# Two-layer attention and mixture-of-experts block: 20 instead of 24 dense experts, and a later, deeper scatter

## The chip, the cores and the metric

One core of a Trainium2 chip. The metric is the time of one execution in device microseconds; less is better. A profiled execution is read for everything that concerns single instructions.

## The reference

`x` is 16 sequences of 128 tokens with 256 channels. Four blocks are applied one after the other, each as `x + block(layernorm(x))`: an attention with decay masks over a context, a mixture of 8 experts of which each token takes 2, an attention over channels, and a mixture of 64 small experts of which each token takes 6. The change concerns the last block alone:

```python
su = x_flat @ w_shared_up                      # 2048 tokens; a shared expert of width 64
y_s, g_s = jnp.split(su, 2, axis=-1)
shared = jax.nn.silu(g_s) * y_s @ w_shared_down
scores = jax.nn.sigmoid(x_flat @ w_gate)
_, topk_idx = jax.lax.top_k(scores, TOPK)      # TOPK = 6 of E = 64
w = jnp.take_along_axis(scores, topk_idx, axis=-1)
w = w / w.sum(-1, keepdims=True)
...                                            # at most CAP = 128 tokens for each expert, in token order
up = jnp.einsum('ecd,edh->ech', x_disp, w_up)  # 64 experts, 128 tokens, hidden width 32 twice
g_r, v_r = jnp.split(up, 2, axis=-1)
out_r = jnp.einsum('ech,ehd->ecd', jax.nn.silu(g_r) * v_r, w_down)
...                                            # each token adds up its 6 weighed rows
return (shared + routed)
```

## The kernel before

The last block treats its 64 experts in two ways.

The first `ND = 24` are dense: every token goes through them, and a weight that is zero where the token did not choose the expert takes the rest away. Four experts of width 32 fill the 128 partitions, so there are `GD = ND / 4 = 6` groups; the 2048 tokens are taken in `NB = 4` blocks of 512. That makes 24 dense steps, numbered `s = b * GD + g`. A step multiplies twice on TensorE (`d_up` for the gate half, 6 matmuls of 512 columns, then for the value half, 6 more; each product is made of three from a high and a low part, the helper `mm3`, lines 160 to 162), takes SiLU on ScalarE (line 1128), multiplies gate and value (`d_inner`, line 1695, the plan's "vmul") and then by the weights (`d_weigh`, line 1702, "wmul") on VectorE, and multiplies down on TensorE (`d_down`, line 2062). Lines 2058 add the shared expert at the first step of each block. `d_result` (line 1710) adds a finished block to the residual `x_res`.

The other `NS = 40` are gathered: POOL (GpSimd) gathers an expert's 128 token rows from DRAM (`gather1`, line 881, into one of `NX = 12` buffers), TensorE turns them (`s_turn`, 2071), multiplies up (`s_ups`, 2079) and down (`s_down`, 2087), and VectorE weighs the result rows into one of 4 buffers `ys1` (`s_weigh`, line 1725). POOL adds these rows by an accumulating scatter to one of two DRAM accumulators (`scatter1`, line 891). Expert `i` goes to accumulator `i % 2`, the last one to accumulator 0. Two scatters to the same accumulator are kept apart: `scatter1` waits until the previous one has landed (`s_st[a]`). `s_weigh` waits until the scatter that last read its buffer has landed.

All engines follow one written order, `plan()`, each taking its own part of it in order. After a few steps of preparation the plan runs through slots `i`. In slot `i` stand: the dense steps due by then, gather `i`, the turn of expert `i - 4` (`LAND = 4`), the up product of expert `i - 5`, the down product and weighing of expert `i - 7`, and scatter `i - 8`. `share` spreads the dense steps over the slots: none in the slots from `LAND` to `LEAD - 1`, two shares in a slot while gathers last, one after. `FIRST = 3` steps stand before the slots and `LAST = 4` after them. In the plan before, the last down product of a gathered expert is in slot 46 and four whole dense steps, 20 to 23, come after slot 47.

At the end SP loads the accumulators, number 1 first, in four parts each (line 775, `fin`), VectorE adds the parts to `x_res` (`z_sum`, line 1734; the plan's "sum", with the accumulator and the part), and SP stores each quarter of the result (line 780). VectorE's order before is: one sum of accumulator 1 after each of the dense steps 20 to 23, then parts 0 to 2 of accumulator 0, the result of the last block, and part 3 of accumulator 0.

Of the kernel before, what the change touches and what calls it, by code (L numbers as in the profile page):

```python
# [13 lines left out]
ALU = mybir.AluOpType  # L14
X = mybir.AxisListType.X

P = 128
B = 16
D = 256
# [20 lines left out]


Q = P // HID1
ND = 24
GD = ND // Q
NS = E1 - ND
NQ = NS // Q
TB = 4
NB = B // TB
# [5 lines left out]
NX = 12  # L54
NR = 4
LAND = 4
HOTS = 2
HALF = HB * TOP1 // HOTS
NG = 4
FIRST = 3  # L60
LAST = 4


YG = 4
# [117 lines left out]
def build(nc, x, ctx, Wh, wg, wo, gamma, beta, wgate0, w1, w3, w2, wgate1, wsu, wsd, wup, wdown, decay, out):  # L182
# [21 lines left out]
    x3_rows = nc.dram_tensor("x3_rows", [(B + 1) * P, RW], F32, kind="Internal").ap()  # L204
    wt_rows = nc.dram_tensor("wt_rows", [ND, B * P], F32, kind="Internal").ap()
    acc_rows = [nc.dram_tensor(f"acc_rows{a}", [(B + 1) * P, D], F32, kind="Internal").ap() for a in range(2)]
# [7 lines left out]
    x_res = keep("x_res", [P, B, D])  # L214
# [101 lines left out]
    x3 = work_e("x3", [P, 2, KD, B * P], F32R)  # L316
    hwT = work_e("hwT", [HS + ND, B * P])
    wrep = work_e("wrep", [P, NR, BT])
# [4 lines left out]
    sparse = Map(nc, work_e.at, END)  # L323
    xg1 = sparse("xg1", [P, NX, RW])
    xgT = sparse("xgT", [P, 3, KD, P])
    sgT = sparse("sgT", [P, Q, P])
    ys1 = sparse("ys1", [P, 4, D])
    fin = [Map(nc, at, END)(f"fin{a}", [P, B, D]) for a, at in enumerate((at_sparse_w, sparse.at))]

    at_xn3 = work_e.at  # L330
# [8 lines left out]
    wt1 = work_e("wt1", [P, B, E1 + 1])  # L339
    hw = work_e("hw", [P, B, HS + ND])  # L340
    sums = work_e("sums", [P, B])
# [44 lines left out]
    y_s = bank[5][:, 0:D]  # L386
# [133 lines left out]
    h_res = Steps(c_res, "y0 y1", NB)  # L520
# [9 lines left out]
    s_st = [sem(f"s_added{a}") for a in range(2)]  # L530

    z_got = [[sem(f"z_sum{a}_{g}") for g in range(NB)] for a in range(2)]
    z_add = Steps(e_ys, " ".join(f"a{a}g{g}" for a in (1, 0) for g in range(NB)))
    z_st = [sem(f"z_stored{g}") for g in range(NB)]
# [7 lines left out]
        yield "wmul", s  # L542
        yield "down", s

    LEAD = LAND + 4

    def share(i):

# [4 lines left out]
    def plan():  # L553

        yield "sums", 0
        yield "sums", 1
        yield "pos", 0
        yield "upg", 0  # L560
        yield "upv", 0
        yield "pos", 1
        yield "keys", 0
        yield "codes", 0
        yield "codet", 0
        yield "vmul", 0
        yield "upg", 1
        yield "upv", 1
        yield "keys", 1
        yield "valid", 0  # L570
        yield "upg", 2
        yield "codes", 1
        yield "turn", 0
        yield "hotp", 0
        yield "table", 0
        yield "vmul", 1
        yield "turn", 1
        yield "codet", 1
        for i in range(NR):
            yield "spread", i  # L580
        yield "hotp", 1
        yield "table", 1
        yield "hotp", 2
        yield "table", 2
        yield "hotp", 3
        yield "table", 3
        yield "wmul", 0
        yield "upv", 2
        yield "index", 0
        yield "vmul", 2  # L590
        yield "down", 0
        yield "upg", 3
        yield "upv", 3
        yield "wmul", 1
        yield "down", 1
        yield "valid", 1
        yield "turn", 2
        yield "turn", 3
        yield "wmul", 2
        yield "down", 2  # L600
        done = FIRST
        for i in range(NS + LEAD):
            want = FIRST + (NB * GD - FIRST - LAST) * shares[i] // shares[-1]
            while done < want:
                yield from step(done)
                done += 1
            if i < NS:
                yield "gather", i
            i -= LAND
            if 0 <= i < NS:  # L610
                yield "sturn", i
            if 0 <= i - 1 < NS:
                yield "sup", i - 1
                yield "sinner", i - 1
            if 0 <= i - 3 < NS:
                yield "sdown", i - 3
            if 0 <= i - 4 < NS:
                yield "scatter", i - 4
        while done < NB * GD:
            yield from step(done)  # L620
            done += 1
            if NB * GD - done < NB:
                yield "sum", (1, NB - 1 - NB * GD + done)
        for g in range(NB - 1):
            yield "sum", (0, g)
        yield "result", NB - 1
        yield "sum", (0, NB - 1)

    def acc_of(i):

        return i % 2 if i < NS - 1 else 0

    def added(i):

        return sum(acc_of(j) == acc_of(i) for j in range(i + 1))
# [30 lines left out]
    def _(sp):  # L666
# [105 lines left out]
        for a in (1, 0):  # L772
            sp.wait_ge(s_st[a], 16 * ADDED[a])
            for g in range(NB):
                sp.dma_start(fin[a][:, g * TB:(g + 1) * TB, :],
                             acc_rows[a][g * BT:(g + 1) * BT, :].rearrange("(a p) d -> p a d", p=P)
                             ).then_inc(z_got[a][g], 16)
        for g in range(NB):
            sp.wait_ge(z_add.sem, z_add.at(0, f"a0g{g}"))
            sp.dma_start(out[g * TB:(g + 1) * TB].rearrange("b p d -> p b d"), x_res[:, g * TB:(g + 1) * TB, :]  # L780
                         ).then_inc(z_st[g], 16)
        for g in range(NB):
            sp.wait_ge(z_st[g], 16)
        for u in range(2):
            sp.wait_ge(d_st[u], 16 * (B // 2))

# [2 lines left out]
    def _(pool):  # L789
# [95 lines left out]
        def scatter1(i):  # L885

            pool.wait_ge(s_ys.sem, s_ys.at(i, "y"))
            a = acc_of(i)
            if added(i) > 1:
                pool.wait_ge(s_st[a], 16 * (added(i) - 1))  # L890
            pool.indirect_dma_start(acc_rows[a], bass.IndirectOffsetOnAxis(idx1[:, i:i + 1].bitcast(U32), 0),  # L891
                                    ys1[:, i % 4, :], None, compute_op=ALU.add).then_inc(s_st[a], 16)

        for what, i in plan():
            if what == "gather":
# [263 lines left out]
    def _(dve):  # L1159
# [334 lines left out]
        for n in range(W1_PARTS):  # L1494
            k, v = n // 2, n % 2
# [96 lines left out]
        def mine(steps, h, name):  # L1592
            dve.wait_ge(steps.sem, steps.at(h, name))
# [110 lines left out]
        def d_result(b):  # L1704
            dve.wait_ge(h_dn.sem, h_dn.at(b * GD + GD - 1, "y"))
            if b == NB - 1:
                mine(z_add, 0, f"a1g{b}")
            for v in range(2):
                part = x_res[:, b * TB + 2 * v:b * TB + 2 * v + 2, :]
                dve.tensor_tensor(part, y_d[v], part, ALU.add).then_inc(h_res.step(f"y{v}"), 1)  # L1710
# [8 lines left out]

        def s_weigh(i):  # L1720
            dve.wait_ge(s_dn.sem, s_dn.at(i, "y"))
            if i >= 4:
                dve.wait_ge(s_st[acc_of(i - 4)], 16 * added(i - 4))
            row_w, row_sum = D + ND + i - 1, D + E1 - 1
            dve.tensor_scalar(ys1[:, i % 4, :], y_s, xg1[:, i % NX, row_w:row_w + 1], xg1[:, i % NX, row_sum:row_sum + 1],  # L1725
                              ALU.mult, ALU.mult).then_inc(s_ys.step("y"), 1)

        def z_sum(a, g):
            part = x_res[:, g * TB:(g + 1) * TB, :]
            dve.wait_ge(z_got[a][g], 16)  # L1730
            if a == 0:
                mine(z_add, 0, f"a1g{g}")
            mine(h_res, g if a == 0 or g < NB - 1 else NB - 2, "y1")
            dve.tensor_tensor(part, part, fin[a][:, g * TB:(g + 1) * TB, :], ALU.add).then_inc(z_add.step(f"a{a}g{g}"), 1)

        def p_rest(t):
# [418 lines left out]
```

## Time and profile before

| | us |
|---|---|
| median of 3 runs | 658.89 (657.49 to 662.38) |
| profiled execution | 656.24 |
| its span, first to last instruction | 654.4 |
| TensorE (PE) busy in the span | 555.8 (85%) |
| VectorE busy | 411.6 (63%) |
| ScalarE busy | 289.6 (44%) |
| POOL busy | 214.1 (33%) |

The profiled execution lies below the three timed runs; 1.84 us of it lie outside the span. Busy shares are means over stages with different limits: the last block's part with gathered experts lies between about 471 and 654 us, and its rows stand below. DMA-issuing instructions of POOL are shown with the time that their preparation takes, not with the transfer; the time from issue to landing is a column of its own.

### The profile page before, as it was taken

The numbers are of one execution on the slowest core, as the hardware profiler recorded it, in microseconds if no ns is written. First come the engines' busy times: TensorE is split into PE (matmuls) and PEld (weight loads), VectorE is DVE, ScalarE is ACT, GpSimd is POOL, SyncE is SP. The second block draws the span as 40 slices with busy tenths as digits, with TensorE's granted clock in tenths as the row PEclk, the third lists the DMA queues.
The fourth block names the chain that finished last, engine by engine and source line by source line (L and its number), as shares of the span: only waits on it lengthen the run. The fifth ranks groups of instructions, "written<-read, shape, count | busy, mean of one in ns | idle before, by whom it ended". The sixth has DMA issues, their size and how long they took to land.

```text
span 654.4 us, 11097 instructions
## 1 busy us (share of the span) xinstructions
PE 555.8 (85%) x2885; PEld 447.4 (68%) x2886; DVE 411.6 (63%) x980; ACT 289.6 (44%) x655; POOL 214.1 (33%) x202
## 2 busy tenths in 40 slices
PE   3898677538999999999999159878899999999984
PEld 2787366436788888888887038666777777777663
DVE  2456688684777777777775588889714344444446
ACT  3344345414666566665563238756322222222210
POOL 1114000111344444444442100000145677677530
PEclk9899999756999999999999659999899999999998
DMA  9200299554111111111110594021354566566577
GB/s 276 62 0 0 80 374 372 175 183 119 42 51 48 45 46 53 51 53 47 45 49 19 192 355 128 10 98 56 81 151 87 105 118 118 103 119 116 81 175 258
DMA packets 57169, 74.33 MB, mean 114 GB/s; under 512 B 8621, under 2 KB 42223, under 8 KB 57136
## 3 DMA queue, kind: packets, MB, share of 16 engines
q1 hardware_dynamic: 45168, 52.42, 25.6%
q0 software_dynamic: 11424, 21.12, 15.4%
q10 hardware_dynamic: 544, 0.39, 0.2%
q8 instruction: 16, 0.26, 0.2%
q14 instruction: 17, 0.14, 0.1%
HBM read 52.83 MB, written 21.99 MB: 114 GB/s over the span
## 4 chain that ended last, share of the span: by engine, by line
PE 68%; DVE 13%; ACT 8%; issue 4%; DMA 4%; DVEq 1%; SPq 0%; ACTq 0%; POOL 0%; POOLq 0%
PE bank L1950 10%; PE bank L160 10%; PE bank L162 9%; PE bank L161 9%; PE bank L2062 6%; PE bank L2087 4%; PE bank L2079 3%; PE bank L1941 2%; DMA rows<-in_ctx 2%; PE bank L1807 2%; PE bank L1802 2%; ACT ex L1053 2%; PE bank L2071 1%; PE bank L1914 1%; ACT tT L916 1%
## 5 line engine op out<-in xcount | busy, mean ns | idle before, releaser
L1484 DVE TENSOR_TENSOR wsp_w_lo<-W,wsp_w_hi 128x1024 fp32r<-128x1024 f32 x78 | 95.5, 1225 | 47.7 <-ACT wsp_w_hi L1028 39.1
L856 POOL DMA_INDIRECT xg<-xn_rows,stage_g x39 | 41.0, 1051 | 129.8 <-issue 84.2
L1028 ACT ACTIVATE wsp_w_hi<-W 128x1024 fp32r x78 | 78.7, 1068 | 3.9 <-DVE rt_wsel L1392 3.9
L881 POOL DMA_INDIRECT xg<-x_rows,idx x40 | 41.5, 1038 | 118.2 <-DVE idx L1690 106.4
L891 POOL DMA_INDIRECT acc_rows<-ys,idx x40 | 64.2, 1606 | 43.4 <-DVE ys L1725 31.2
L1950 PE MATMUL bank<-W,hTc 128*128 x312 | 73.8, 379 | 1.3 <-DVE ys L1465 1.3
L160 PE MATMUL bank<-wsp_w_hi,xTc_hi 128*128 128x512 f32 x156 | 72.5, 465 | 2.7 <-DVE xTc_lo L1472 2.7
L1950 PEld LDWEIGHTS bank<-W,hTc 128*128 128x128 f32 x312 | 58.9, 189 | 11.0 <-issue 1.9
L162 PE MATMUL bank<-wsp_w_hi,xTc_lo 128*128 128x512 f32 x156 | 62.1, 398 | 0.0
L161 PE MATMUL bank<-wsp_w_lo,xTc_hi 128*128 128x512 f32 x156 | 61.5, 394 | 0.0
L861 POOL DMA_INDIRECT y_rows<-ys,stage_s x39 | 50.6, 1296 | 25.5 <-DVE ys L1465 15.1
L1717 DVE TENSOR_TENSOR hTz<-sgT,bank 32x128 f32<-32x128 f32 x40 | 11.2, 281 | 75.6 <-ACT sgT L1140 75.5
L1010 ACT ACTIVATE sa<-bank 128x512 f32<-128x512 f32 x39 | 23.3, 598 | 72.9 <-PE bank L162 72.9
L160 PE MATMUL bank<-x,wup_d_hi 128*128 128x512 f32 x96 | 44.3, 461 | 3.0 <-ACT gated L1128 1.5
L2062 PE MATMUL bank<-wdn,hTd 128*128 128x256 f32 x192 | 45.7, 381 | 0.0
L1134 ACT ACTIVATE xgT<-bank 128x256 f32<-128x256 f32 x40 | 15.3, 384 | 65.1 <-PE bank L2071 64.8
L1128 ACT ACTIVATE gated<-bank 128x512 f32<-128x512 f32 x24 | 14.3, 597 | 60.0 <-PE bank L162 60.0
L2062 PEld LDWEIGHTS bank<-wdn,hTd 128*128 128x128 f32 x192 | 35.9, 189 | 6.8 <-issue 1.3
L162 PE MATMUL bank<-x,wup_d_lo 128*128 128x512 f32 x96 | 38.0, 395 | 0.0
L161 PE MATMUL bank<-x,wup_d_hi 128*128 128x512 f32 x96 | 37.8, 394 | 0.0
L1972 PE MATMUL bank<-xn,ctx 128*128 128x256 f32 x64 | 20.5, 450 | 19.9 <-DVE xn L1540 16.5
L160 PEld LDWEIGHTS bank<-wsp_w_hi,xTc_hi 128*128 128x128 f32 x156 | 30.0, 192 | 7.5 <-DVE xTc_lo L1472 3.1
(266 smaller groups left out, 1208.8 us busy)
## 6 DMA issues: line engine op xcount, KB each, us to landing
W<-in_L_ffn_w SPq DMA_DIRECT2D x24, 512.0 KB, 9.8
wrep<-wt_rows SPq DMA_DIRECT2D x96, 64.0 KB
acc_rows<-zeros SPq DMA_DIRECT2D x2, 2176.0 KB, 11.4
yin<-y_rows SPq DMA_DIRECT2D x4, 1024.0 KB, 9.2
fin<-acc_rows SPq DMA_DIRECT2D x8, 512.0 KB, 6.1
xn_rows<-rows SPq DMA_DIRECT2D x16, 128.0 KB, 4.0
wdn<-in_L_ffn_w_down SPq DMA_DIRECT2D x1, 2048.0 KB, 18.9
x_rows<-xn SPq DMA_DIRECT2D x16, 128.0 KB, 1.7
```

What stands on the lines that cost most here:

```text
L160: pe.matmul(out, lh, rh, start=first, stop=False, **kw)
L161: pe.matmul(out, lh, rl, start=False, stop=False, **kw)
L162: return pe.matmul(out, ll, rh, start=False, stop=last, **kw)
L856: pool.indirect_dma_start(xg[:, u, :], None, xn_rows, bass.IndirectOffsetOnAxis(stage_g[:, u, :].bitcast(U32), 0)).then_inc(e_xg[u], 16)
L861: pool.indirect_dma_start(y_rows, bass.IndirectOffsetOnAxis(stage_s[:, u, :].bitcast(U32), 0), ys[:, u, :], None, bounds_check=B * P * TOP ...
L881: pool.indirect_dma_start(xg1[:, i % NX, :], None, x3_rows, bass.IndirectOffsetOnAxis(idx1[:, i:i + 1].bitcast(U32), 0)).then_inc(s_got[i ...
L891: pool.indirect_dma_start(acc_rows[a], bass.IndirectOffsetOnAxis(idx1[:, i:i + 1].bitcast(U32), 0), ys1[:, i % 4, :], None, compute_op=ALU ...
L1028: act.activation(wsp[n][0][:, u, :], part, ACT.Copy).then_inc(e_whi[n].step("hi"), 1)
L1484: dve.tensor_tensor(wsp[n][1][:, u, :], part, wsp[n][0][:, u, :].bitcast(F32), ALU.subtract).then_inc(e_wlo[n].step("lo"), 1)
L1950: mm = pe.matmul(y_c, hTc[:, u, k, :], w2_part[:, k * D:(k + 1) * D], start=k == 0, stop=k == KI - 1)
L2062: mm = pe.matmul(y_d[j // 2][:, j % 2, :], hTd[:, s % 3, j * P:(j + 1) * P], wdn[:, g, :], start=False, stop=g == GD - 1 and j % 2 == 1, s ...
L2087: pe.matmul(y_s, hTz[:, i % Q, :], wdn[:, GD + i // Q, :], start=True, stop=True).then_inc(s_dn.step("y"), 1)
```

## The change

Four experts go from the dense to the gathered kind: 20 dense (`GD = 5`, 20 steps) and 44 gathered. Three dense steps instead of four stand after the slots. Scatter `i - 10` stands in slot `i` instead of `i - 8`, two experts later in POOL's order, and there are `NY = 8` buffers of weighed rows instead of 4. The slots without a dense step are 4 to 9 instead of 4 to 7. The gate's buffers become 5. At the end, sums 0 and 1 of accumulator 1 stand behind dense step 17, sums 2 and 3 and the first sum of accumulator 0 behind step 18; after the last step, 19, come the other sums of accumulator 0, and then the last block's result. The last quarter of the output is stored in two halves, each when its half of the result is added.

```diff
-ND = 24
+ND = 20
...
-NG = 4
+NG = 5
+NY = 8
 FIRST = 3
-LAST = 4
+LAST = 3
...
-    ys1 = sparse("ys1", [P, 4, D])
+    ys1 = sparse("ys1", [P, NY, D])
...
-    LEAD = LAND + 4
+    LEAD = LAND + 6
...
-            if 0 <= i - 4 < NS:
-                yield "scatter", i - 4
+            if 0 <= i - 6 < NS:
+                yield "scatter", i - 6
         while done < NB * GD:
             yield from step(done)
             done += 1
-            if NB * GD - done < NB:
-                yield "sum", (1, NB - 1 - NB * GD + done)
-        for g in range(NB - 1):
+            if done == NB * GD - 2:
+                yield "sum", (1, 0)
+                yield "sum", (1, 1)
+            elif done == NB * GD - 1:
+                yield "sum", (1, 2)
+                yield "sum", (1, 3)
+                yield "sum", (0, 0)
+        for g in range(1, NB):
             yield "sum", (0, g)
         yield "result", NB - 1
-        yield "sum", (0, NB - 1)
...
-        for g in range(NB):
+        for g in range(NB - 1):
             sp.wait_ge(z_add.sem, z_add.at(0, f"a0g{g}"))
             sp.dma_start(out[g * TB:(g + 1) * TB].rearrange("b p d -> p b d"), x_res[:, g * TB:(g + 1) * TB, :]
                          ).then_inc(z_st[g], 16)
+        for v in range(2):
+            a = (NB - 1) * TB + 2 * v
+            sp.wait_ge(h_res.sem, h_res.at(NB - 1, f"y{v}"))
+            sp.dma_start(out[a:a + 2].rearrange("b p d -> p b d"), x_res[:, a:a + 2, :]).then_inc(z_st[NB - 1], 16)
...
-                                    ys1[:, i % 4, :], None, compute_op=ALU.add).then_inc(s_st[a], 16)
+                                    ys1[:, i % NY, :], None, compute_op=ALU.add).then_inc(s_st[a], 16)
...
             if b == NB - 1:
-                mine(z_add, 0, f"a1g{b}")
+                mine(z_add, 0, f"a0g{b}")
...
-            if i >= 4:
-                dve.wait_ge(s_st[acc_of(i - 4)], 16 * added(i - 4))
+            if i >= NY:
+                dve.wait_ge(s_st[acc_of(i - NY)], 16 * added(i - NY))
...
-            mine(h_res, g if a == 0 or g < NB - 1 else NB - 2, "y1")
+            mine(h_res, min(g, NB - 2), "y1")
```

## Rows read from the trace of the kernel before

**Rows 1.** Windows: us, each engine's busy time (instructions), granted clock, DMA share, GB/s.
```profile
490.00:605.00 115.00, 114.74 (x554) 86.02 (x555) 47.50 (x98) 29.82 (x80) 81.42 (x62) 1.00 0.59 109
468.00:469.00 1.00, 1.00 (x19) 1.00 (x18) 0.06 (x1) 0.00 (x0) 0.00 (x0) 0.50 0.70 131
```

**Rows 2.** Chain that ended last, PE part: start us, length, line, instructions.
```profile
587.57 1.73 PE bank L2062 x8
...
595.04 1.73 PE bank L2062 x8
...
598.41 0.58 PE bank L2079 x4
...
599.84 0.58 PE bank L2079 x4
```

**Rows 3.** Waits, window 440 to 655: waiter, releaser, total us, times, longest.
```profile
POOL acc_rows L891 <- DVE ys L1725: 31.2, 13, 10.1
```

**Rows 4.** POOL's timeline: start us, length, instruction, idle time before it and its releaser.
```profile
493.03 1.59 POOL L891 DMA_INDIRECT acc_rows<-ys,idx  x1 [10.12 <-DVE ys L1725]
...
531.66 1.59 POOL L891 DMA_INDIRECT acc_rows<-ys,idx  x1 [0.36 <-issue]
...
534.84 1.59 POOL L891 DMA_INDIRECT acc_rows<-ys,idx  x1 [0.30 <-issue]
...
593.48 1.44 POOL L881 DMA_INDIRECT xg<-x_rows,idx  x1 [0.30 <-issue]
...
605.43 1.59 POOL L891 DMA_INDIRECT acc_rows<-ys,idx  x1 [0.30 <-issue]
...
620.59 1.55 POOL L891 DMA_INDIRECT acc_rows<-ys,idx  x1 [3.83 <-DVE ys L1725]
...
625.21 2.04 POOL L891 DMA_INDIRECT acc_rows<-ys,idx  x1 [1.22 <-DVE ys L1725]
630.76 1.55 POOL L891 DMA_INDIRECT acc_rows<-ys,idx  x1 [3.51 <-issue]
```

**Rows 5.** Line L1725, all 40: ns minimum, median, maximum, first and last start.
```profile
L1725 DVE TENSOR_SCALAR ys<-bank,xg x40: 542/544/545, 492.2 to 624.0; 128x256 f32<-128x256 f32 x40
```

**Rows 6.** Groups by shape, window 449 to 500: busy us, mean ns, idle before.
```profile
L1111 ACT ACTIVATE code<-code 128x240 bf16<-128x240 bf16 x16 | 4.9, 390 | 2.3 <-DVE code L1661 2.3
L1661 DVE TENSOR_TENSOR code<-whole,iota_row 128x1920 bf16<-128x1920 f32 x2 | 4.3, 2151 | 0.0
...
L1116 ACT ACTIVATE code<-code,spare 128x1920 bf16<-128x1920 bf16 x2 | 3.8, 1889 | 0.0
```

**Rows 7.** DMA issues of the last stage: count, size, median us from issue to landing.
```profile
out<-x_res SPq DMA_DIRECT2D x4, 512.0 KB, 3.3
...
acc_rows<-ys,idx POOLq DMA_INDIRECT x40, 3.9
```

**Rows 8.** The last scatter alone, and its landing.
```profile
L891 POOL DMA_INDIRECT acc_rows<-ys,idx x1: 1549/1549/1549, 630.8 to 630.8; - x1
...
DMA to landing us min/median/max: 7.7/7.7/7.7
```

**Rows 9.** SP's queue: the loads of the two accumulators, four each.
```profile
628.88 2.07 SPq L775 DMA_DIRECT2D fin<-acc_rows  x4
...
638.46 2.01 SPq L775 DMA_DIRECT2D fin<-acc_rows  x4
```

**Rows 10.** The eight accumulator loads: us from issue to landing.
```profile
DMA to landing us min/median/max: 4.1/6.1/8.4
```

**Rows 11.** VectorE's timeline at the end.
```profile
642.08 0.69 DVE L1695 TENSOR_TENSOR gated<-gated,bank 128x512 f32<-128x512 f32 x1 [1.93 <-PE bank L162]
...
643.40 4.62 DVE L1734 TENSOR_TENSOR x_res<-x_res,fin 128x1024 f32<-128x1024 f32 x4
...
647.95 1.28 DVE L1710 TENSOR_TENSOR x_res<-bank,x_res 128x512 f32<-128x512 f32 x2
649.36 1.23 DVE L1734 TENSOR_TENSOR x_res<-x_res,fin 128x1024 f32<-128x1024 f32 x1
```

More of the change, by code:

```diff
@@ L781, in _ @@
                          ).then_inc(z_st[g], 16)
+        for v in range(2):
+            a = (NB - 1) * TB + 2 * v
+            sp.wait_ge(h_res.sem, h_res.at(NB - 1, f"y{v}"))
+            sp.dma_start(out[a:a + 2].rearrange("b p d -> p b d"), x_res[:, a:a + 2, :]).then_inc(z_st[NB - 1], 16)
         for g in range(NB):
-            sp.wait_ge(z_st[g], 16)
+            sp.wait_ge(z_st[g], 16 if g < NB - 1 else 32)
         for u in range(2):
@@ L1721, in s_weigh @@
             dve.wait_ge(s_dn.sem, s_dn.at(i, "y"))
-            if i >= 4:
-                dve.wait_ge(s_st[acc_of(i - 4)], 16 * added(i - 4))
+            if i >= NY:
+                dve.wait_ge(s_st[acc_of(i - NY)], 16 * added(i - NY))
             row_w, row_sum = D + ND + i - 1, D + E1 - 1
-            dve.tensor_scalar(ys1[:, i % 4, :], y_s, xg1[:, i % NX, row_w:row_w + 1], xg1[:, i % NX, row_sum:row_sum + 1],
+            dve.tensor_scalar(ys1[:, i % NY, :], y_s, xg1[:, i % NX, row_w:row_w + 1], xg1[:, i % NX, row_sum:row_sum + 1],
                               ALU.mult, ALU.mult).then_inc(s_ys.step("y"), 1)
```

## Prediction

> **What bounds the kernel now.** I read the last block in four steps. First the windows, to see which engine is full: from 490 to 605 us TensorE is busy 114.74 of 115.00 us at a granted clock of 1.00, POOL 81.42 [rows 1]. So the loop of gathered experts and dense steps is bound by TensorE, and work taken from it shortens this stretch until another engine is late. Second the chain that ended last, for TensorE's prices. Two dense steps with two gathered experts between begin at 587.57 and 595.04, 7.47 us apart; two neighbouring experts begin 1.43 us apart [rows 2]. A dense step is 7.47 - 2 x 1.43 = 4.61 us, a gathered expert 1.43. Third POOL, whose waits and timeline show how near it is to being the bound: it waits 31.2 us in 13 waits for weighed rows [rows 3], 10.1 of them ahead of the first scatter [rows 4]; where it doesn't wait, a scatter (1.59), a gather and two gaps of 0.30 take 534.84 - 531.66 = 3.18 us [rows 4]. Over the loop the mean is (605.43 - 493.03) / 31 = 3.63 us. POOL is idle only 0.45 us per expert. Fourth the end: VectorE's sums need SP's loads, and SP's second set of loads needs the last scatter, which starts at 630.76 and lands 7.7 us later [rows 8], at 638.46, where that set begins [rows 9]. From there to the span's end at 654.4 it is 15.94 us. This end is tight on two sides, since TensorE's last value product also releases VectorE only at 642.08 [rows 11].
>
> **TensorE's part.** Four dense steps go, four gathered experts come: -4 x 4.61 + 4 x 1.43 = -12.7 us. The last weighing of a gathered expert now starts at 624.0 and takes 0.54 [rows 5]. Counting the plan, 15 dense steps (4 to 18) lie between the first turn and it; after the change 12 (4 to 15). So it ends at 624.5 - 3 x 4.61 + 4 x 1.43 = 616.4, plus the preparation below.
>
> **Preparation.** The code tables have 44 columns instead of 40. On the way to the gathers stand two VectorE compares of 2151 ns, 16 ScalarE copies whose bodies overlap (about 0.31 us each from the next) and two of 1889 ns [rows 6]. A tenth more of one compare, of the 16 and of the two is 0.2 + 0.3 + 0.4 = 0.9 us. It could be 0 where TensorE covers it, or 1.4 with the other compare and the table products, which run partly at half clock (0.50 at 468) [rows 1]. I take 0.9: everything later moves by it. The smaller dense weights, transposes and spreads, and the other split of the weight loads, I cost at nothing: they lie under waits for other loads earlier, and the loads have over 60 us until their use.
>
> **POOL's part, which I make the sum with.** The scatter stands two experts later, so POOL may issue gathers 0 to 10 before it needs weighed rows, and later may run three slots ahead of TensorE instead of one. Eight buffers let VectorE write on while POOL lags. Nothing but these two queues is moved past: the scatter passes two gathers on POOL, and the gathers keep their place against TensorE. The first scatter still needs the first weighing, at 493.03 + 0.9 = 493.9. Then come 33 pairs of gather and scatter. Does POOL still wait? TensorE needs for the same 33 experts and the 10 dense steps between them 33 x 1.43 + 10 x 4.61 = 93 us and some 4 for the shared expert; POOL needs 33 x 3.18 = 104.9 and, as five gathers of the loop took 1.44 instead of 0.99 (the last at 593.48, one in about seven pairs), 4.7 x 0.45 = 2.1 more: 107.0 [rows 4]. POOL is now the slower, by 10 us, and scatter 33 starts at 600.9. This is the step on which the forecast turns: TensorE's 12.7 us are mostly not to be had.
>
> Ten scatters follow without gathers. Each waits for the one before the last, on its accumulator. Such a pair starts 625.21 - 620.59 = 4.62 us apart [rows 4], 3.9 of it landing [rows 7]. So scatter 41 starts 4 x 4.62 = 18.5 later, with one of the long issues (2.04 for 1.55) 19.0: 619.9. Scatter 42 follows 1.9 behind, at 621.8, and scatter 43, on the same accumulator, 5.55 after that (as 630.76 follows 625.21), at 627.3 [rows 4]. The rows are ready long before (617.3). If all four links took 5.55 instead, it would be 3.7 later; that is the upper bound. The last scatter thus starts 3.5 us earlier than now, though there are four more.
>
> **The loads.** Accumulator 1 is complete when scatter 41 lands, 623.8. Now these loads start at 628.88, and the last of the four, issued about 630.45 [rows 9], lands 8.4 later [rows 10], some 10.0 after the first issue. The last scatter, issued 1.9 us into this stream, landed only 0.4 before its end; alone it takes 3.9. After the change the stream ends at 633.8 and the last scatter is 3.5 us into it. It lands at 633.4 if the stream holds it as before, at 635.0 if it takes its 7.7 again, at 631.2 if nothing holds it. I take 634.2, between the first two, as that is what the row shows. SP's second loads start there, 4.3 earlier than now.
>
> The Trainium skill, "DMA: Bandwidth & Descriptors", section "SWDGE vs HWDGE vs iDMA", says that queues fed by software and by hardware are different ones inside a DMA engine and that "the engine round-robins between them". By that the scatter would not wait for the stream's end. The row speaks against it, since it landed at that end; the rule's result is a rival below.
>
> **The end, in its new order.** Behind step 18 VectorE stands at the first sum of accumulator 0, and the last dense step's two products and its down product are queued behind that. The first part lands 4.1 after its issue [rows 10]: 638.3. The sum takes 1.15 (four in 4.62), the two products 0.69 and some gap each [rows 11]: 640.9. Three sums to 644.4, the result 1.28 to 645.7. From VectorE's end at 650.59 to the span's end it is 3.8 now [rows 11], the store's 3.3 [rows 7] in it: 649.5. TensorE has stood idle by then, and its last down product may run at half clock; twice 1.9 us would put the result at 644.8 instead of 644.4. With gaps I take 650.0, that is 15.8 after the loads, as long as now: reordering the sums hides nothing more, as each order ends with a chain from the last landing. Step 19 costs 1.5 of it, which the sums that no longer stand behind the result give back.
>
> **Sum.** 650.0 - 654.4 = -4.4 us of span. The profiled execution would go from 656.24 to 651.8. Against the median of the runs shown, 658.89, which is 2.65 above it: 654.5.
>
> **Rivals.**
> *TensorE's saving reaches the end.* If POOL went below 2.9 us a pair, as its 0.30 gaps might if they were not its own, the last scatter would follow the last weighing, and the end would move by -12.7 + 0.9: 647.1. For it: in the windows TensorE alone is full. Against: the pairs without a wait take 3.18 again and again. Chance 0.09.
> *The stream doesn't hold the last scatter.* It lands at 631.2, 3.0 earlier, but its loads then queue behind the rest of the first stream, up to 2.6 us. I take 2.1 more gain: -6.5, 652.4. For it: the scatter comes later into the stream. Against: its 7.7 us [rows 8]. Chance 0.16.
> *The stream holds the last two.* Scatter 42 starts 2.0 before the loads instead of 3.7 as now. If it too lands at 633.4, scatter 43 starts 1.35 later and lands at 638.7; the end is 654.5, no change: 658.9. Chance 0.11.
> *POOL isn't freed, and it is slower.* The waits put down to weighed rows [rows 3] may be POOL's or the rings' own, so that 3.63 us is the true pace. Then 33 pairs take 119.7 instead of 107.0, and the end is 12.7 later: +8.3, 667.2. It turns slower from a mean pair of (107.0 + 4.4) / 33 = 3.38 us, since four more scatters have to pass. Against: 3.18 wherever rows are ready. Chance 0.07.
>
> **How the numbers follow.** The forecast has 0.57. Its own range, from the preparation (-0.9 to +0.5), the scatter links (up to +3.7), the last landing and the spread of the runs, is 650.5 to 658.5. A measurement of this kernel can tell about 1%, 6.6 us, from no change. Beyond -6.6 lie a fifth of the forecast, half of the second rival and the first: 0.11 + 0.08 + 0.09 = 0.28. Beyond +6.6 lies the last rival and a hundredth of the rest: 0.08. Within: 0.64. The range 649.5 to 660 leaves out the first and the last rival and a few hundredths of the forecast.
>
> **What would show it.** Right: POOL's pairs 3.2 us apart without waits for weighed rows from the first scatter to about 601; scatters in pairs 4.6 apart after it; TensorE's gathered work over by 617 and TensorE idle between its last three dense steps, with VectorE waiting for loads before the first sum of each accumulator; SP's second loads at about 634 and 15 to 16 us to the end. Wrong: waits of POOL for VectorE inside the loop, pairs above 3.4, TensorE waiting for a gather, or the second loads after 638.

## The result, and the profile after

The changed kernel took 649.72 us (median of 4, 647.01 to 650.98) beside 658.3 us of the kernel before (median of 4): ratio 0.9873 [0.9835, 0.9911]. Run again later with more rounds it took 650.44 (median of 6) beside 656.79 (median of 23), 0.9898 [0.9869, 0.9926]. So the gain is 6.4 to 8.6 us. The profiled execution went from 656.24 to 649.89, 6.35 less. The time lies in the range given (649.5 to 660), 0.2 us inside its fast end; 4.4 us of gain had been forecast.

The windows of the profile after (columns as in [rows 1]: window, length, busy us and count of PE, PEld, DVE, ACT and POOL, granted clock, DMA share, GB/s):

```profile
424.00:430.00 6.00, 4.21 (x26) 3.47 (x24) 4.49 (x17) 2.82 (x8) 0.00 (x0) 0.83 0.25 89
430.00:436.00 6.00, 5.23 (x30) 4.88 (x28) 3.22 (x16) 3.03 (x15) 0.00 (x0) 0.60 0.19 66
460.00:465.00 5.00, 3.19 (x32) 2.75 (x31) 4.72 (x4) 4.09 (x11) 0.00 (x0) 0.79 0.00 0
465.00:470.00 5.00, 4.09 (x54) 3.91 (x53) 1.76 (x1) 2.54 (x2) 0.00 (x0) 0.56 0.29 86
490.00:605.00 115.00, 114.03 (x569) 84.00 (x568) 50.76 (x108) 34.09 (x96) 89.05 (x68) 1.00 0.60 112
605.00:625.00 20.00, 18.39 (x80) 13.56 (x80) 7.51 (x14) 2.90 (x7) 12.73 (x8) 1.00 0.58 69
625.00:648.00 23.00, 11.74 (x37) 8.65 (x36) 13.22 (x14) 0.60 (x1) 1.55 (x1) 0.82 0.89 283
```

TensorE is as full as before from 490 to 605, which by itself looks as if nothing had changed there. POOL tells more: 89.05 us busy for 81.42 [rows 1]. Its waits after (releaser, us in total, times, longest):

```profile
POOL acc_rows L900 <- issue: 12.4, 35, 1.4
POOL xg L890 <- issue: 11.3, 37, 0.3
POOL acc_rows L900 <- DVE ys L1734: 10.1, 6, 7.5
```

The 31.2 us in 13 waits for weighed rows [rows 3] are 10.1 in 6, and 7.5 of these stand ahead of the first scatter. What is left are gaps of 0.30 us in front of nearly every DMA. POOL's timeline after, from the first scatter, then scatters 33 and 40; scatters 41, 42 and 43 are the last three rows:

```profile
495.13 1.60 POOL L900 DMA_INDIRECT acc_rows<-ys,idx  x1 [7.51 <-DVE ys L1734]
497.03 0.99 POOL L890 DMA_INDIRECT xg<-x_rows,idx  x1 [0.30 <-issue]
498.32 1.59 POOL L900 DMA_INDIRECT acc_rows<-ys,idx  x1 [0.30 <-issue]
...
601.15 1.59 POOL L900 DMA_INDIRECT acc_rows<-ys,idx  x1 [0.30 <-issue]
...
617.48 1.55 POOL L900 DMA_INDIRECT acc_rows<-ys,idx  x1 [0.96 <-DVE ys L1734]
619.48 1.72 POOL L900 DMA_INDIRECT acc_rows<-ys,idx  x1 [0.45 <-issue]
621.99 1.71 POOL L900 DMA_INDIRECT acc_rows<-ys,idx  x1 [0.79 <-DMA acc_rows<-ys,idx]
628.12 1.55 POOL L900 DMA_INDIRECT acc_rows<-ys,idx  x1 [4.42 <-DMA acc_rows<-ys,idx]
```

498.32 - 495.13 = 3.19 us a pair, and (601.15 - 495.13) / 33 = 3.21 over the loop: POOL is the bound of it now, with no slack. Scatter 40, at 617.48, is put down to VectorE, but a wait for several semaphores is put down in this view to the one that came last, and its own rows had long been weighed:

```profile
613.71 0.54 DVE L1734 TENSOR_SCALAR ys<-bank,xg 128x256 f32<-128x256 f32 x1
```

This is the weighing of expert 40; it ended 3.2 us before the scatter started. Set side by side in this way, the first scatter starts 0.3 us behind the weighing of its own rows and each of the other 43 starts 2.0 to 9.7 us behind it, whatever the view names. In the execution before, 12 of 40 scatters started within 0.4 us of theirs. The line that weighs (minimum, median, maximum ns, first and last start) shows TensorE's side: the last gathered expert is weighed at 617.9 instead of 624.0 [rows 5].

```profile
L1734 DVE TENSOR_SCALAR ys<-bank,xg x44: 542/544/546, 494.3 to 617.9; 128x256 f32<-128x256 f32 x44
```

The end of the chain that ended last (start, us, what) now leads through scatters and loads, where before it led through TensorE's dense steps:

```profile
613.03 3.48 DMA acc_rows<-ys,idx
...
617.48 3.78 DMA acc_rows<-ys,idx
...
621.99 5.40 DMA acc_rows<-ys,idx
...
628.12 5.40 DMA acc_rows<-ys,idx
633.54 4.00 DMA fin<-acc_rows
...
640.17 3.42 PE bank L2071 x8
```

SP's first loads start at 623.37 (before 628.88 [rows 9]), the second at 633.54 (before 638.46). VectorE's timeline of the end, in the new order:

```profile
632.59 2.35 DVE L1743 TENSOR_TENSOR x_res<-x_res,fin 128x1024 f32<-128x1024 f32 x2
637.57 1.22 DVE L1743 TENSOR_TENSOR x_res<-x_res,fin 128x1024 f32<-128x1024 f32 x1 [2.62 <-DMA fin<-acc_rows]
638.71 0.68 DVE L1704 TENSOR_TENSOR gated<-gated,bank 128x512 f32<-128x512 f32 x1
...
640.03 3.49 DVE L1743 TENSOR_TENSOR x_res<-x_res,fin 128x1024 f32<-128x1024 f32 x3
643.63 1.29 DVE L1719 TENSOR_TENSOR x_res<-bank,x_res 128x512 f32<-128x512 f32 x2
```

From the second loads to the span's end at 648.1 it is now 14.56 us instead of 15.94. Ahead of the experts this execution lost time. The first gather starts at 473.64 (before 471.30), and TensorE's granted clock was lower in four windows. Those of the execution before:

```profile
424.00:430.00 6.00, 4.21 (x29) 3.38 (x29) 3.89 (x16) 1.75 (x7) 0.00 (x0) 1.00 0.25 87
430.00:436.00 6.00, 4.43 (x38) 3.90 (x36) 4.45 (x20) 4.46 (x17) 0.00 (x0) 1.00 0.25 87
460.00:465.00 5.00, 3.86 (x52) 3.68 (x52) 3.83 (x3) 4.21 (x11) 0.00 (x0) 1.00 0.07 17
465.00:470.00 5.00, 4.06 (x50) 3.97 (x51) 2.79 (x4) 0.88 (x1) 0.00 (x0) 0.73 0.54 103
```

The first two lie in a stage that the change doesn't touch, the last two in the last block's preparation.

### The profile page after: what moved, and what is told of

Same layout as the page of the kernel before. It is cut to its first block, busy times and chain, and to the rows that moved or that the text cites. A ratio compares the mean times of both kernels' runs of the same rounds, so it can differ in the third digit from the quotient of the medians.

```text
span 648.1 us, 11013 instructions
## 1 busy us (share of the span) xinstructions
PE 550.8 (85%) x2837; PEld 443.0 (68%) x2838; DVE 409.9 (63%) x980; ACT 290.0 (45%) x659; POOL 222.4 (34%) x210
## 3 DMA queue, kind: packets, MB, share of 16 engines
q1 hardware_dynamic: 44392, 51.33, 24.7%
## 4 chain that ended last, share of the span: by engine, by line
PE 64%; DVE 12%; ACT 8%; DMA 8%; issue 5%; DVEq 1%; POOL 1%; SPq 1%; ACTq 0%; POOLq 0%
PE bank L1959 10%; PE bank L161 9%; PE bank L163 8%; PE bank L162 8%; PE bank L2071 5%; PE bank L2096 4%; PE bank L2088 4%; DMA acc_rows<-ys,idx 3%; PE bank L1950 3%; DMA rows<-in_ctx 2%; PE bank L1816 2%; ACT ex L1062 2%; PE bank L1811 2%; PE bank L2080 1%; PE bank L1923 1%
## 5 line engine op out<-in xcount | busy, mean ns | idle before, releaser
L890 POOL DMA_INDIRECT xg<-x_rows,idx x44 | 43.9, 997 | 123.2 <-DVE idx L1699 110.1
L900 POOL DMA_INDIRECT acc_rows<-ys,idx x44 | 70.4, 1600 | 28.7 <-issue 12.4
L1143 ACT ACTIVATE xgT<-bank 128x256 f32<-128x256 f32 x44 | 16.9, 384 | 60.9 <-PE bank L2080 60.6
L2071 PE MATMUL bank<-wdn,hTd 128*128 128x256 f32 x160 | 40.8, 401 | 3.1 <-DVE hTd L1711 3.1
L161 PE MATMUL bank<-x,wup_d_hi 128*128 128x512 f32 x80 | 37.3, 466 | 5.7 <-DVE gated L1704 3.7
L2071 PEld LDWEIGHTS bank<-wdn,hTd 128*128 128x128 f32 x160 | 31.8, 202 | 9.9 <-DVE hTd L1711 3.5
L163 PEld LDWEIGHTS bank<-wsp_w_hi,xTc_lo 128*128 128x128 f32 x156 | 29.6, 190 | 7.1
L1137 ACT ACTIVATE gated<-bank 128x512 f32<-128x512 f32 x20 | 11.9, 596 | 49.5 <-PE bank L163 49.5
L162 PEld LDWEIGHTS bank<-wsp_w_lo,xTc_hi 128*128 128x128 f32 x156 | 30.0, 193 | 4.5
## 6 DMA issues: line engine op xcount, KB each, us to landing
W<-in_L_ffn_w SPq DMA_DIRECT2D x24, 512.0 KB, 10.1
```

The lines of the kernel that those rows point to most:

```text
L161: pe.matmul(out, lh, rh, start=first, stop=False, **kw)
L162: pe.matmul(out, lh, rl, start=False, stop=False, **kw)
L163: return pe.matmul(out, ll, rh, start=False, stop=last, **kw)
L890: pool.indirect_dma_start(xg1[:, i % NX, :], None, x3_rows, bass.IndirectOffsetOnAxis(idx1[:, i:i + 1].bitcast(U32), 0)).then_inc(s_got[i ...
L2071: mm = pe.matmul(y_d[j // 2][:, j % 2, :], hTd[:, s % 3, j * P:(j + 1) * P], wdn[:, g, :], start=False, stop=g == GD - 1 and j % 2 == 1, s ...
```

## The experiments

The theory: POOL's queue bounds the loop, and the end hangs on the landing of scatter 41, since the first loads follow it, the last scatter lands with their stream, and the second loads follow that. The rivals: TensorE's saving does the work and POOL only follows; the link of scatters 42 and 43 on one accumulator is on the path; the gain lies in the buffers or in the order at the end.

What each profiled execution showed, in us from its own first gather, so that the preparation doesn't blur it (start of the first gather; from there to the first scatter and to SP's first loads; from first to second loads; from these to the span's end), with the median, and the ratio to the kernel before in runs taken side by side:

| | 1st gather | 1st scatter | 1st loads | to 2nd | to end | median | ratio [95%] |
|---|---|---|---|---|---|---|---|
| before | 471.30 | 21.7 | 157.6 | 9.6 | 15.9 | 656.79 to 658.3 | 1 |
| changed | 473.64 | 21.5 | 149.7 | 10.2 | 14.6 | 649.72 | 0.9873 [0.9835, 0.9911] |
| changed, again | 473.14 | 22.0 | 152.5 | 9.5 | 14.9 | 650.44 | 0.9898 [0.9869, 0.9926] |
| 24 dense | 473.56 | 22.5 | 157.5 | 10.1 | 15.2 | 657.43 | 1.0019 [0.9993, 1.0045] |
| 16 dense | 477.31 | 16.8 | 156.7 | 9.9 | 14.4 | 659.85 | 1.0028 [1.0002, 1.0055] |
| two products | 475.47 | 19.9 | 148.2 | 9.9 | 14.5 | 649.79 | 0.987 [0.9807, 0.9933] |
| early start | 475.23 | 17.1 | 147.6 | 10.0 | 14.7 | 648.26 | 0.9859 [0.9809, 0.9909] |
| old scatter | 475.12 | 22.0 | 152.7 | 10.5 | 14.7 | 654.98 | 0.9971 [0.9945, 0.9996] |
| four buffers | 471.02 | 21.2 | 151.4 | 10.6 | 14.7 | 652.06 | 0.9938 [0.9913, 0.9963] |
| old end | 473.39 | 22.0 | 150.6 | 10.3 | 15.9 | 653.54 | 0.9951 [0.9926, 0.9975] |
| old end, again | 472.60 | 21.2 | 150.3 | 10.6 | 16.8 | 653.01 | 0.9937 [0.9916, 0.9959] |
| last apart | 474.34 | 21.4 | 152.4 | - | - | 651.97 | 0.9925 [0.9897, 0.9953] |
| early, last 5 | 475.94 | 16.7 | 145.7 | 10.6 | 14.9 | 647.62 | 0.985 [0.9809, 0.9892] |
| more gathers | 472.61 | 16.8 | 143.8 | 10.5 | 14.6 | 644.64 | 0.9832 [0.9793, 0.987] |

The two rows of the changed kernel differ by 2.7 us at the first loads: single profiles don't tell less than that apart, and only medians do.

**24 dense experts** (all else as changed):

```diff
-ND = 20
+ND = 24
```

> The changed kernel with 24 dense and 40 gathered experts again, but with its later scatter, eight buffers and new end. Theory (POOL's chain of pairs and landings sets the end of the changed kernel, TensorE has some 10 us to spare): TensorE gets 12.7 us of work back, uses up the spare time and sets the end again; 655 to 660 us. Rival A (TensorE sets the end in both): 649.7 + 12.7 = 662. Rival B (the later scatter, the buffers or the new end made the gain, the split nothing): 650.

657.43, no change against before. POOL waits for weighed rows as it did before the change:

```profile
POOL acc_rows L900 <- DVE ys L1734: 31.6, 13, 8.7
```

The first loads come 157.5 us after the first gather, as before. Later scatters, eight buffers and the new end, without the four experts, give nothing that shows: TensorE sets the pace.

**16 dense experts** (48 gathered; two tiles of the routing are placed elsewhere in memory, so that it fits):

```diff
-ND = 20
+ND = 16
```

> The changed kernel with 16 dense and 48 gathered experts (three small tiles placed elsewhere to keep them apart). Theory: POOL has four pairs of 3.18 us more, 12.7, and the code tables grow by 1 to 2 us: 662 to 666. Rival A (TensorE sets the end): it loses another 12.7 us of work, 637.

659.85: TensorE lost another four dense steps, and the kernel became 10 us slower than the changed one. POOL's timeline, in the loop and at the last scatter:

```profile
497.25 1.59 POOL L900 DMA_INDIRECT acc_rows<-ys,idx  x1 [0.30 <-issue]
499.15 0.99 POOL L890 DMA_INDIRECT xg<-x_rows,idx  x1 [0.30 <-issue]
500.45 1.58 POOL L900 DMA_INDIRECT acc_rows<-ys,idx  x1 [0.30 <-issue]
...
636.79 1.55 POOL L900 DMA_INDIRECT acc_rows<-ys,idx  x1 [3.05 <-DMA acc_rows<-ys,idx]
```

The pair is 500.45 - 497.25 = 3.20 us again, so four more experts cost POOL 4 x 3.2 = 12.8. With fewer dense steps the first scatter stands 16.8 instead of 21.5 us behind the first gather, which leaves 8.1; at the first loads it was 7.0. The rest of the 10 us lies ahead of the first gather, which came 3.7 later, behind tables that grow again. The time stayed under the 662 to 666 that were expected, as the earlier start wasn't counted there. That TensorE's saving reaches the end falls with this run.

**Two products** for the dense up product instead of three (the product of the high weights with the low part of the rows is left out):

```diff
-                mm = mm3(pe, up_d[v], tuple(w), x3_parts(k, b * BT, BT), k == 0, k == KD - 1)
+                (wh, wl), (xh, xl) = w, x3_parts(k, b * BT, BT)
+                pe.matmul(up_d[v], wh, xh, start=k == 0, stop=False)
+                mm = pe.matmul(up_d[v], wl, xh, start=False, stop=k == KD - 1)
```

> The changed kernel without the third product of each dense up product (the high part of the weights times the low part of the rows is left out of the computation). TensorE loses 4 of 12 matmuls of 0.23 us in each of 20 steps, 18 us, 13 of them inside the loop. Theory: only the products ahead of the first weighed rows count, 2 to 3 us: 646.5 to 648. Rival A: 632 to 637.

649.79, no change against the changed kernel, though the last expert is weighed at 613.3 instead of 617.9. The first scatter came 1.6 us sooner after the first gather, as the theory has it, but the first gather itself was 1.8 later; the small gain that was expected (646.5 to 648) was not seen.

**An early start**: no dense step in any slot ahead of slot `LEAD`, so that the first experts are weighed sooner.

```diff
-        return 0 if LAND <= i < LEAD else 2 if i < NS else 1
+        return 0 if i < LEAD else 2 if i < NS else 1
```

> The changed kernel with no dense step in the slots before the first gathered experts: step 3, which stands before the first turn, moves behind it. No work is added or removed. Theory: the first scatter and with it POOL's whole chain start one dense step, 4.6 us, earlier: 645. Rival A (TensorE sets the end, and its work is the same): 649.7.

648.26, where 645 was expected. The first scatter came 4.4 us sooner after the first gather, as expected, but only 2.1 were left at the first loads. The line that weighs suggests a reason:

```profile
L1734 DVE TENSOR_SCALAR ys<-bank,xg x44: 542/544/548, 491.5 to 619.5; 128x256 f32<-128x256 f32 x44
```

The last weighing went from 617.9 to 619.5: the dense steps taken from the front stand at the back. But the last scatters don't wait for it. Scatter 41 is put down to VectorE, and these are the weighing of its own rows, the scatter, and the landing of scatter 39 on the same accumulator, which started at 614.39:

```profile
616.74 0.54 DVE L1734 TENSOR_SCALAR ys<-bank,xg 128x256 f32<-128x256 f32 x1
618.94 1.55 POOL L900 DMA_INDIRECT acc_rows<-ys,idx  x1 [0.96 <-DVE ys L1734]
DMA to landing us min/median/max: 3.8/3.8/3.8
```

Its rows were ready 1.7 us before it started. What it followed is the landing at 614.39 + 3.8 = 618.2, by 0.7 us, as scatter 42 follows the landing of 40 in the profile after. The 2.3 us were lost elsewhere: 0.9 in the loop, and 1.4 between scatters 33 and 41, where scatter 33 took 5.1 to land and scatter 35 waited for it. Together they are less than the 2.7 by which two profiles of the changed kernel differ at the first loads. TensorE is near, but it isn't seen to bind.

**The early start with five dense steps kept for the end** (the diff above, and):

```diff
-LAST = 3
+LAST = 5
```

> The changed kernel with no dense step before the first gathered experts, as in e4_start_early, and five dense steps after the slots instead of three. No work is added or removed. Theory: e4_start_early gave 1.4 of its 4.6 us because TensorE delivered the last weighed rows only at about 619.5 us, when POOL wanted them; two steps fewer before them free POOL, and the whole 4.5 us show: 644 to 646. Rival (something else holds POOL's chain there): 648.

647.62, where 644 to 646 was expected and 648 by the rival; the first gather was 2.3 us late in this profile. From it the first loads come 145.7 us later instead of 149.7. The last weighing is at 608.9, but as no scatter behind the first waited for rows in the run before either, the step from 2.1 to 4.0 us can't be put down to it, and the medians of the two runs (648.26 and 647.62) don't tell them apart. That an earlier start of POOL's chain reaches the end is clear only from the run with more gathers below.

**The old scatter**, two experts earlier, with four buffers:

```diff
-NY = 8
+NY = 4
...
-    LEAD = LAND + 6
+    LEAD = LAND + 4
...
-            if 0 <= i - 6 < NS:
-                yield "scatter", i - 6
+            if 0 <= i - 4 < NS:
+                yield "scatter", i - 4
```

> The changed kernel with the old scatter: two experts earlier in POOL's order, four buffers, slots 4 to 7 without a dense step. The split 20/44 and the new end stay. Theory (POOL's pairs of 3.18 us set the loop): POOL may run ahead by one slot only and waits for rows again where a dense step stands between two experts; a mean pair of 3.3 to 3.4 us, 4 to 7 us more: 653 to 657. Rival (the split alone made the gain): 650.

654.98: of the gain some 2 us are left. POOL issues 9 gathers instead of 11 ahead of its first scatter, which starts no sooner (22.0 us after the first gather), so two more pairs follow it. That it waits for VectorE shows in the first wait, 10.0 us for 7.5:

```profile
POOL acc_rows L900 <- DVE ys L1734: 14.1, 7, 10.0
```

**Four buffers** with the later scatter kept:

```diff
-NY = 8
+NY = 4
```

> The changed kernel with four buffers of weighed rows instead of eight, the scatter two experts later as in the changed kernel. Theory (the later scatter helps because POOL issues two more gathers in its idle time ahead of the first scatter, and POOL is then the late one, so that rows four ahead are enough): 0 to 2 us above the changed kernel. Rival (VectorE blocks on a buffer, and TensorE behind it): as e5_old_scatter, 5 us above.

652.06 beside 650.44 of the changed kernel taken with it, 1.6 more, with intervals that overlap. The buffers do leave a trace: scatter 40 starts 0.3 us behind the weighing of its rows, scatter 41 0.7, where in the changed kernel it was 3.2 and 3.8. The old scatter with four buffers lost some 2 us more than this (0.9971 for 0.9938 of the kernel before). That agrees with two pairs more and two lone scatters fewer, 2 x (3.2 - 2.3) = 1.8 us, but the runs don't separate these 2 us from the noise.

**The old end**: four steps kept for it, the sums and stores in their old order.

```diff
-LAST = 3
+LAST = 4
...
+            if NB * GD - done < NB:
+                yield "sum", (1, NB - 1 - NB * GD + done)
+        for g in range(NB - 1):
             yield "sum", (0, g)
         yield "result", NB - 1
+        yield "sum", (0, NB - 1)
```

> The changed kernel with the old end: four dense steps after the slots, the old order of the sums, the output stored in quarters. Theory: from the second loads to the end 15.9 us as before instead of 14.6, all else as it is: 650 to 652. Rival (the new end made the gain): 656 to 658.

> The kernel of e6_old_end again, beside the changed kernel. In e6_old_end the trace had 15.94 us from the second loads to the end against 14.56, the median 3.8 us. Theory (the new end is worth what the trace shows): 1 to 2.5 us above the changed kernel of the same call. Rival (the new end made half of the gain): 4 us or more above it.

653.54, where 650 to 652 was expected, and 653.01 beside the changed kernel's 650.44 taken with it: the new end is worth some 2.6 us, for the 1 to 2.5 expected of the second run. The second interval still touches the changed kernel's; the first run and the column to the end (15.9 and 16.8 for 14.4 to 15.2) point the same way, with 1.4 and 1.8 us of it. VectorE's timeline of the second of these runs:

```profile
638.16 0.69 DVE L1696 TENSOR_TENSOR gated<-gated,bank 128x512 f32<-128x512 f32 x1 [2.93 <-PE bank L163]
638.88 0.69 DVE L1703 TENSOR_TENSOR hTd<-gated,wrep 128x512 f32<-128x512 f32 x1
639.49 4.62 DVE L1735 TENSOR_TENSOR x_res<-x_res,fin 128x1024 f32<-128x1024 f32 x4
644.03 1.28 DVE L1711 TENSOR_TENSOR x_res<-bank,x_res 128x512 f32<-128x512 f32 x2
645.44 1.23 DVE L1735 TENSOR_TENSOR x_res<-x_res,fin 128x1024 f32<-128x1024 f32 x1
```

The last dense step stands ahead of the sums and waits 2.93 us for TensorE; behind it the fourth sum of accumulator 1, the first three of accumulator 0, the result and one more sum follow in a row. In the new order four sums of accumulator 1 lie before the second landing, and the result is last.

**The changed kernel again**, as control for the three runs beside it (no edit).

> The changed kernel itself, word for word, beside the next three on one chip, as their measure: 648 to 651.

650.44. The chain of its profile shows scatters 42 and 43:

```profile
622.27 3.83 DMA acc_rows<-ys,idx
...
626.83 8.23 DMA acc_rows<-ys,idx
635.07 4.23 DMA fin<-acc_rows
```

Here the first loads started at 625.59, so scatter 42, which landed 0.5 after that, took 3.83, and scatter 43, 1.24 behind their start, took 8.23. In the profile after, the first loads started at 623.37; there 42 landed among them after 5.40, and 43, 4.75 behind their start, took 5.40 too. The second loads start 9.5 and 10.2 us behind the first.

**The last two scatters on separate accumulators**, so that the one loaded first is complete with scatter 42:

```diff
-        return i % 2 if i < NS - 1 else 0
+        return 1 - i % 2
```

> The changed kernel with the accumulators alternating to the last: expert 43 on accumulator 0, expert 42 on accumulator 1, so that the last scatter no longer waits for the one just before it. Theory now (in all traces so far the second loads start 9.6 to 10.2 us after the first ones, whenever the last scatter was issued: the stream of the first loads sets that time): the first loads start 2.4 us later, the second ones follow them at once; 649 to 651. Rival (the link between the last two scatters is on the path, as the prediction's sum had it): 645 to 646.

651.97. The last scatter starts at 625.14 instead of 628.12, and all eight loads go out in a row from 626.72:

```profile
626.72 9.73 SPq L780 DMA_DIRECT2D fin<-acc_rows  x8
```

The link is taken away and the end isn't earlier: it comes 23.2 us behind the first loads instead of 24.7 (24.4 in the repetition), but these wait for scatter 42 and start 2.7 later after the first gather than in the profile after (no later than in the repetition). So the link of 42 and 43 was worth some 1.5 us at most, not the 4 to 5 of the rival, and the median shows nothing of it. The expectation was 649 to 651. What is left as the step that counts is the landing that releases the first loads; this run moved it the other way, so it doesn't show that by itself.

**More gathers ahead**: the early start with five steps at the end, 14 buffers of gathered rows and the scatter another two experts later. Gather 12 waits for TensorE's reads of the memory that the added buffers take.

```diff
-NX = 12
+NX = 14
...
-LAST = 3
+LAST = 5
...
-    LEAD = LAND + 6
+    LEAD = LAND + 8
...
-        return 0 if LAND <= i < LEAD else 2 if i < NS else 1
+        return 0 if i < LEAD else 2 if i < NS else 1
...
-            if 0 <= i - 6 < NS:
-                yield "scatter", i - 6
+            if 0 <= i - 8 < NS:
+                yield "scatter", i - 8
...
+            if i == 12:
+                after(pool, q_hs, q_turn)
             if i >= NX:
                 pool.wait_ge(s_ys.sem, s_ys.at(i - NX, "y"))
```

> The kernel of e8_early_last5 with the scatter two experts later again and 14 gather buffers (and a wait ahead of gather 12, whose buffer lies over tiles still in use): 13 gathers instead of 11 ahead of the first scatter, 31 pairs instead of 33 after it. Theory: 2 x (3.2 - 2.3) = 1.8 us below e8_early_last5, 645 to 646.5. Rival (the chain's head is no longer what counts): 647.6.

644.64 beside 650.44 of the changed kernel taken with it and 656.79 before: the fastest of all; its interval just touches that of the changed kernel, but each of its 4 runs (643.19 to 647.72) is faster than all 6 of that one (648.76 to 651.78). POOL's timeline:

```profile
487.88 0.95 POOL L892 DMA_INDIRECT xg<-x_rows,idx  x1 [0.30 <-issue]
489.39 1.59 POOL L902 DMA_INDIRECT acc_rows<-ys,idx  x1 [0.57 <-DVE ys L1736]
```

Thirteen gathers are out before the first scatter, and the 7.51 us that POOL stood idle there, 3.05 with the early start alone, are 0.57. The first loads come 143.8 us after the first gather. So POOL's start and pace set the end while TensorE keeps ahead.

## Why the prediction came out as it did

**POOL becomes the bound: right.** Pairs of 3.18 us without waits were forecast to bring scatter 33 to 600.9; it started at 601.15, 8.4 us behind the weighing of its rows (10 were forecast). That TensorE's 12.7 us don't all reach the end was shown from both sides: giving TensorE less to do, by two products or by 16 dense experts, gained nothing or lost 10 us, and the four experts put back cost the whole gain. The last weighing was forecast to end at 617.3 and ended at 618.4.

**Preparation: the instructions right, their clock not foreseen.** The groups by shape of the profile after (busy us, mean ns):

```profile
L1120 ACT ACTIVATE code<-code 128x264 bf16<-128x264 bf16 x16 | 5.2, 410 | 2.6 <-DVE code L1670 2.6
L1670 DVE TENSOR_TENSOR code<-whole,iota_row 128x2112 bf16<-128x2112 f32 x2 | 4.7, 2349 | 0.0
L1125 ACT ACTIVATE code<-code,spare 128x2112 bf16<-128x2112 bf16 x2 | 4.1, 2052 | 0.0
```

Against [rows 6] a compare costs 0.2 more, 16 copies 16 x 0.020 = 0.3 and the two long ones 2 x 0.163 = 0.3: 0.8 us, for 0.9 forecast. The first scatter was still 1.2 later than forecast (495.13 for 493.9). Of the 2.3 us by which the first gather is late, only 0.5 had come by 448: the stage around 424 to 443 took longer, at granted clocks of 0.83 and 0.60, but it had begun 1.2 us earlier. The other 1.8 arise behind it, 0.8 of them in these instructions; what remains stands where TensorE was granted 0.79 and 0.56 instead of 1.00 and 0.73, and that the clock cost it isn't shown. Executions differ there: the first gather started anywhere from 471.02 to 475.94 in the kernels with 20 dense experts.

**The loop's length: a little short.** 107.0 us were forecast for 33 pairs, with 2.1 of it for long issues; it was 106.02.

**The tail: right.** Scatters 41, 42 and 43 were forecast at 619.9, 621.8 and 627.3 and started at 619.48, 621.99 and 628.12; the first loads at 623.8, started 623.37.

**The stream holds the last scatter: right, and more firmly than one row could say.** The second loads were forecast at 634.2 and started at 633.54. In all 13 profiles with two sets of loads the second began 9.5 to 10.6 us after the first, whether the last scatter was issued 1.2 us into the first set or 6.1. Its landing took what was left of the stream, to within 0.5 us of the last load's landing: 8.2 us where it was issued 1.2 behind the first loads, 7.7 at 1.9, 7.1 at 2.8, 5.4 at 4.8 and 4.0 at 6.1 (the profiles of the repetition, of before, of 16 dense experts, of the changed kernel and of 24 dense experts). The last of these is no sign of holding, as a scatter with no stream takes about as long. The rival by which the stream doesn't hold it gave 652.4, nearer to the measured time, but it had the scatter landing 3.9 us after its start wherever that is, and this didn't show. The Trainium skill, "DMA: Bandwidth & Descriptors", section "SWDGE vs HWDGE vs iDMA", says that the DMA engine takes turns between queues fed by software and by hardware; no run here shows an accumulating scatter profiting from that. The rival in which the stream holds the last two has half a case: scatter 42 took 5.40 in this profile. It cost little, as the second loads came 10.2 us behind the first all the same, and taking the link away gained nothing.

**The end: the step that failed.** The prediction held that "reordering the sums hides nothing more", and took 15.8 us from the second loads. It was 14.56, and 14.4 to 15.2 in all runs with the new end, 15.9 to 16.8 with the old; put back alone the old end cost 2.6 us in the median. The chain of VectorE was priced right: its end was forecast 645.7 - 634.2 = 11.5 us behind the second loads and came 644.92 - 633.54 = 11.4 behind them. In the kernel before it was 650.59 - 638.46 = 12.1, so that the prediction's own sum already hid 0.6 us, against its sentence. In the old order the last dense step, for which VectorE waits [rows 11], and the fourth sum of accumulator 1 still stand ahead of the sums of accumulator 0 when these have landed; in the new one VectorE has done all of accumulator 1 and stands idle 2.62 us until the landing. What was mis-sized is the term behind VectorE: 3.8 us to the span's end were carried over from the kernel before, though the last store had been halved, and it was 648.1 - 644.92 = 3.2; and 0.5 more was added for gaps that didn't show. Of the 1.4 us that the profiles show between the two ends, 0.8 are thus the order and 0.6 the store; how the 2.6 us of the medians divide wasn't tried. TensorE's last down product ran slowly, as foreseen (3.42 us in the chain after 3.15 us of idleness, at a granted clock of 0.62 from 639.5 to 644, where it takes 1.73 in the loop at 1.00 [rows 2]), but only 0.1 us of it stood behind the third sum, so it cost next to nothing.

**From the span to the median: the other part of the difference.** The forecast of 654.5 itself missed by 4.8 us: the 649.72 lies outside the forecast's own range of 650.5 to 658.5, and to a gain of more than 6.6 us the prediction gave a chance of 0.28. That the wide range held, by 0.2 us, is in part luck. The forecast added 2.65 us, because the profiled execution before lay that far below its runs. The one after lay 0.17 above its own. Of the 4.8 us between 654.5 and 649.72, 1.9 are the span (648.1 for 650.0: 1.2 the end, 0.7 the loop, the tail and the stream) and the rest is this. Between the profiled executions, and between the medians of the larger repetition, the change is 6.35 us for 4.4 forecast.

What stays open: the two measured gains, 8.6 and 6.4 us, have overlapping intervals, and the part of each that is the preparation's clock wasn't separated. Why the stream of plain loads holds an accumulating scatter to its end was not tried either; a run with smaller loads could have told.

## What to carry to other kernels

When an engine is full in the loop, look at how much the next one has left before taking work from the first: POOL had 0.45 us an expert, which made 12.7 us of saved TensorE time worth 6 to 9, the new end's share included, and nothing beyond that. A queue with a fixed cost per item is then bought time here by starting it earlier (gathers issued ahead of the first scatter, dense work moved behind it); what this uses up is the other engine's lead, 3.2 us at scatter 40 in the changed kernel and 1.7 at scatter 41 with the early start. Read that lead from the two timelines, the row's making against its use, and not from the releaser that a wait with several semaphores is put down to. At the end, time a chain from what releases the first transfer of the last stream, not from the last item in it.

## What the runs showed of the hardware

An accumulating scatter that falls into a stream of four 512 KB loads took 8.2 us to land where it was issued 1.2 us into the stream and 4.0 where it was 6.1: it landed within 0.5 us of the last load. In front of one it took 3.8. POOL's two indirect DMAs cost it 0.99 us for a gather and 1.59 for a scatter, each with 0.30 before the next: 3.18 to 3.20 us for a pair, with 40, 44 or 48 experts.
